# Projections inside the 3x3 conv, another turn of engines in the softmax steps, normalisation without the buffer ring

**Profile.** How to read it: one execution, slowest core, us unless ns; L and a number is a source line. 1 busy time by engine, 2 the same in 40 slices (tenths; PEclk the granted TensorE clock), 3 DMA queues, 4 the chain that set the end, 5 groups by cost and what they waited for, 6 DMA issues and landing times.

```text
span 3508.2 us, 61379 instructions
## 1 busy us (share of the span) xinstructions
PE 3112.1 (89%) x27308; PEld 1577.0 (45%) x27308; DVE 1896.2 (54%) x2463; ACT 1579.4 (45%) x1822; POOL 1159.3 (33%) x824
## 2 busy tenths in 40 slices
PE   4689988999999999999889899999999999988997
PEld 4434453454544544444444545345454444434453
DVE  5537465465645565364753646445553646527463
ACT  1316373173623555254741727326452446417272
POOL 1105261061512533143520616115341344215161
PEclk8889999999999999999999999999999999999998
DMA  4100000100010000100002000010001000000001
GB/s 140 66 25 28 28 8 19 75 2 28 14 60 28 1 28 25 49 28 18 11 25 75 2 28 11 33 58 2 28 22 52 28 1 28 25 36 17 1 8 42
DMA packets 35896, 105.61 MB, mean 30 GB/s; under 512 B 12976, under 2 KB 15024, under 8 KB 32944
## 3 DMA queue, kind: packets, MB, share of 16 engines
q1 hardware_dynamic: 35632, 101.69, 8.1%
HBM read 80.18 MB, written 21.50 MB: 29 GB/s over the span
## 4 chain that ended last, share of the span: by engine, by line
PE 63%; DVE 15%; ACT 8%; issue 7%; POOL 6%; DMA 1%; SPq 0%; POOLq 0%; ACTq 0%; DVEq 0%
PE ps_u L644 42%; PE ps_u L803 9%; DVE row_max L1158 5%; ACT wide L949 3%; PE ps_o L825 2%; PE ps_u L777 2%; DVE qk L1147 2%; POOL probs L1285 2%; PE ps_o L826 2%; PE ps_o L827 2%; ACT ps_u L949 2%; POOL wide L1265 1%; DVE wide L970 1%; PE ps_u L663 1%; DVE y_pad L1198 1%
## 5 line engine op out<-in xcount | busy, mean ns | idle before, releaser
L1285 POOL TENSOR_TENSOR probs<-wide,probs 128x1024 f16<-128x1024 f32 x336 | 721.9, 2148 | 682.8 <-ACT probs L953 669.5
L644 PE MATMUL ps_u<-y_pad,w_c 128*128 128x512 f16 x3456 | 790.1, 390 | 19.2 <-DVE y_pad L1198 19.2
L1158 DVE TENSOR_REDUCE row_max<-ps_u 128x2 f32<-128x1024 f32 x512 | 617.7, 1220 | 143.0 <-PE ps_u L777 143.0
L970 DVE SCALAR_TENSOR_TENSOR wide<-wide 128x512 f32<-128x512 f32 x256 | 187.0, 731 | 694.0 <-ACT wide L871 693.7
L644 PEld LDWEIGHTS ps_u<-y_pad,w_c 128*128 128x128 f16 x3456 | 339.7, 99 | 454.6 <-issue 49.2
L803 PE MATMUL ps_u<-qk 64*128 64x512 f16 x3072 | 422.4, 381 | 48.2 <-ACT shift_rows L941 19.6
L825 PE MATMUL ps_o<-v_ext,probs 128*128 128x65 f16 x4096 | 431.5, 193 | 30.8 <-POOL probs L1285 24.6
L825 PEld LDWEIGHTS ps_o<-v_ext,probs 128*128 128x128 f16 x4096 | 375.4, 96 | 181.2 <-issue 129.0
L870 ACT ACTIVATE wide<-ps_u,par_m_t 128x512 f32<-128x512 f32 x128 | 99.0, 773 | 750.7 <-PE ps_u L644 750.7
L826 PE MATMUL ps_o<-v_ext,probs 128*128 128x64 f16 x4096 | 429.1, 195 | 0.0
L827 PE MATMUL ps_o<-v_ext,probs 128*128 128x65 f16 x4096 | 426.5, 191 | 0.0
(11 more groups left out here) (178 smaller groups left out, 4007.5 us busy)
## 6 DMA issues: line engine op xcount, KB each, us to landing
w_c<-w_c_dram SPq DMA_DIRECT2D x15, 2304.0 KB, 8.8
xn<-in_x_dram SPq DMA_DIRECT2D x32, 512.0 KB, 5.7
o_nat<-in_x_dram SPq DMA_DIRECT2D x64, 256.0 KB, 2.7
out_dram<-qk SPq DMA_DIRECT2D x32, 512.0 KB, 2.6
w_c_dram<-w_c SPq DMA_DIRECT2D x2, 2304.0 KB, 7.9
qk<-in_L_conv_m_cv_w_dram SPq DMA_DIRECT2D x2, 1152.0 KB, 7.1
probs<-in_L_conv_m_cv_w_dram SPq DMA_DIRECT2D x2, 1152.0 KB, 10.8
probs<-in_L_conv_cv_w_dram SPq DMA_DIRECT2D x2, 1024.0 KB, 12.7
```

What stands on the lines that cost most here:

```text
L644: ins = e.matmul(o, lhsT, rhs, start=start and k == 0, stop=stop and k == len(pairs) - 1)
L970: e.scalar_tensor_tensor(yh, th, 1.0, yh, ALU.add, ALU.mult).then_inc(*dve_u.up(*tile))
L1158: e.reduce_max(row_max[:, g % 2, :, it, half], ps_u[:, use.slot:use.slot + 2, :], axis=AX.X).then_inc(*dve_max.up(i, b, g, half, it))
L1285: e.tensor_tensor(p_part(s, 1), wide[:, w.slot, :], p_part(s, 0), ALU.subtract).then_inc(*pool_lo.up("p", i, b, s))
```

**Timings so far.**

| | before |
|---|---|
| time, median of 3 runs | 3509.83 us (3509.13 to 3510.2) |
| profiled execution, time | 3509.95 us |
| profiled execution, span | 3508.2 us |
| granted TensorE clock, mean | 0.97 |
| PE (TensorE matmul) busy | 3112.1 us, 89% |
| DVE (VectorE) busy | 1896.2 us, 54% |
| ACT (ScalarE) busy | 1579.4 us, 45% |
| POOL (GpSimd) busy | 1159.3 us, 33% |
| chain of waits that ended last | PE 63%, DVE 15%, ACT 8%, issue 7%, POOL 6% |

**Task.**

```python
t = cbs(x, cv1_w, cv1_bn, 0)                      # x here is _gn(x): group norm, 32 groups
ys = [t[:, :C], t[:, C:]]                         # C = 256
for i in range(N):                                # N = 2 bottlenecks
    yi = ys[-1]
    z = cbs(yi, m_cv1_w[i], m_cv1_bn[i], 1)       # 3x3 conv, batch norm, silu
    z = bot_attention(z, m_qkv_w[i], m_rw[i], m_rh[i])
    z = jax.nn.silu(bn_eval(conv2d(z, m_cv2_w[i], 0), m_cv2_bn[i]))
    ys.append(yi + z)
return cbs(jnp.concatenate(ys, axis=1), cv2_w, cv2_bn, 0)

def bot_attention(x, qkv_w, rw, rh):              # 4 heads of 64, 1024 positions
    qkv = conv2d(x, qkv_w, 0).reshape(b, 3, HEADS, HD, hw)
    q, k, v = (qkv[:, 0], qkv[:, 1], qkv[:, 2])
    r = (rw + rh).reshape(1, HEADS, HD, hw)
    logits = jnp.einsum('bhdi,bhdj->bhij', q, k + r) * HD ** (-0.5)
    a = jax.nn.softmax(logits, axis=-1)
    out = jnp.einsum('bhij,bhdj->bhdi', a, v)
...
x = x + _L0_conv_ref(_gn(x), ...)
x = x + _L1_conv_ref(_gn(x), ...)                 # a masked 1x1 conv, 512 to 512
```

**Patch.** Three things. The first half's q and k of head pair 0 are projected between the conv tiles (0, 1) and (1, 1), four maxima are computed between the quarters of conv tile (1, 1), and the other projections are put in a new order, all of them ahead of the first step. From step 22 (`LAST_MAX`) on, where no maxima are left, even steps are cast and subtracted by GpSimd and odd steps are cast by ScalarE and subtracted by VectorE; before that the turn of three stays. The normalised map of layer 1 goes to `z` and to the last two tiles of `y_pad`, which are free then, in place of `wide`; VectorE's work on a cv1 tile is split in two steps (`cv1_out`, `cv1_lo`), and the four normalisations stand together ahead of the third tile's output on GpSimd.

```diff
--- before.py
+++ after.py
@@ -192,6 +192,13 @@
         def pad_view(t, part, r0, c0, rows):
             m = y_pad[:, t, part, :].rearrange("p (r c) -> p r c", c=WP)
             return m[:, r0:r0 + rows, c0:c0 + W]
+
+        normed = [z[:, t, :, :].rearrange("p s n -> p (s n)").bitcast(F32) for t in range(HT)]
+        normed += [y_pad[:, HT + t, :, :].rearrange("p s n -> p (s n)")[:, 0:2 * HW].bitcast(F32) for t in range(HT, 2 * HT)]
+
+        def normed_at(slot, t, w):
+
+            return wide[:, w.slot, :] if slot == 0 else normed[t]
 
         def y_half(t, part, n):
             if t < HT:
@@ -384,14 +391,14 @@
         GROUPS_OF = [(n, pair) for n in range(2) for pair in range(HT)]
         STEPS = len(GROUPS_OF) * JT
         MAX_AHEAD = 2
+        LAST_MAX = STEPS - JT - MAX_AHEAD
         NORM_PARTS = {(0, 0, 0): 1, (0, 0, 1): 0, (0, 1, 0): 1, (0, 1, 1): 1, (1, 0, 0): 1, (1, 0, 1): 1, (1, 1, 0): 2, (1, 1, 1): 0}
-        FIRST = (("q", 0, 0), ("k", 0, 0), ("k", 0, 1), ("q", 1, 0), ("k", 1, 0), ("v", 0), ("k", 1, 1), ("v", 1), ("v", 2))
-        MAXIMA_AFTER = (0, 0, 1, 1, 2, 1, 2, 1, 0)
-        LATER = {-1: ("q", 0, 1), 1: ("v", 3), 2: ("q", 1, 1)}
+        HALF_0 = (("q", 1, 0), ("k", 1, 0), ("v", 0), ("v", 1))
+        HALF_1 = ((("k", 0, 1), 0), (("v", 2), 1), (("k", 1, 1), 1), (("q", 0, 1), 2), (("q", 1, 1), 0))
 
         def way(s):
 
-            return (("scalar", "vector"), ("scalar", "pool"), ("pool", "pool"))[s % 3]
+            return (("scalar", "vector"), ("scalar", "pool"), ("pool", "pool"))[s % 3 if s < LAST_MAX else 2 - 2 * (s % 2)]
 
         def plan_maxima(i, b):
             for g, (n, pair) in enumerate(GROUPS_OF):
@@ -422,17 +429,6 @@
             if not conv_use:
                 conv_begin(i, b, 0, 0)
                 conv_begin(i, b, 1, 0)
-            for n in range(2):
-                for m in range(HT):
-                    if n == 1:
-                        conv_begin(i, b, m, n)
-                    banks.ends(conv_use[b, m, n], 3.9, 1.8)
-                    plan("conv_end", i, b, m, n, conv_use.pop((b, m, n)), wide_ring.take(("dve_lo", ("m1", i, b, m, n))))
-                    for _ in range(NORM_PARTS[b, n, m]):
-                        next(ahead, None)
-            if (i, b) != (B - 1, NB - 1):
-                plan("c3_load", i, b)
-
             maxima = plan_maxima(i, b)
 
             def piece(kind, *at):
@@ -442,13 +438,32 @@
                 else:
                     plan("project", *key, banks.take(2.6, 1.6, ("dve_lo", key)))
 
-            for at, count in zip(FIRST, MAXIMA_AFTER):
+            def conv_end(m, n):
+                banks.ends(conv_use[b, m, n], 3.9, 1.8)
+                plan("conv_end", i, b, m, n, conv_use.pop((b, m, n)), wide_ring.take(("dve_lo", ("m1", i, b, m, n))))
+                for _ in range(NORM_PARTS[b, n, m]):
+                    next(ahead, None)
+
+            conv_end(0, 0)
+            conv_end(1, 0)
+            conv_begin(i, b, 0, 1)
+            conv_end(0, 1)
+            piece("q", 0, 0)
+            piece("k", 0, 0)
+            for _ in plan_conv_begin(i, b, 1, 1):
+                next(maxima)
+            conv_end(1, 1)
+            if (i, b) != (B - 1, NB - 1):
+                plan("c3_load", i, b)
+            for at in HALF_0:
+                piece(*at)
+            for at, count in HALF_1:
                 piece(*at)
                 for _ in range(count):
                     next(maxima)
             next(maxima)
             plan_shift_row(i, b, 0)
-            piece(*LATER[-1])
+            piece("v", 3)
 
             o_uses, threads = {}, []
             begins = {JT * 2 + 6: lambda: plan_transpose(i, b, 0, 0), JT * 2 + 7: lambda: plan_transpose(i, b, 1, 0),
@@ -463,6 +478,7 @@
                 if jt == JT - 1:
                     plan("normalise", i, b, g)
 
+            late = None
             for s in range(STEPS):
                 if s >= LAG:
                     plan_av(s - LAG)
@@ -477,16 +493,14 @@
                 plan("logits", i, b, s, use, w)
                 if s % JT == JT - MAX_AHEAD and s // JT + 1 < len(GROUPS_OF):
                     plan_shift_row(i, b, s // JT + 1)
-                if s and way(s - 1)[1] == "vector":
-                    plan("p_lo", i, b, s - 1, before)
-                before = use
-                if s in LATER:
-                    piece(*LATER[s])
+                if late:
+                    plan("p_lo", *late)
+                late = None if w else (i, b, s, use)
                 if s in begins:
                     begins[s]()
                 for thread in threads:
                     next(thread, None)
-            assert way(STEPS - 1)[1] == "pool" and LAG == 4
+            assert LAG == 4
 
             if b + 1 < NB:
                 fill = chain(*(plan_conv_begin(i, b + 1, m, 0) for m in range(HT)))
@@ -532,7 +547,7 @@
                 plan_bottleneck(i, b, ahead)
             for m in range(CT):
                 cv2(i, m, 1)
-            tiles = []
+            tiles, outs = [], []
 
             def cv1_tile(count=1):
                 for _ in range(count if i + 1 < B else 0):
@@ -541,7 +556,15 @@
 
             def cv1_out(count=1):
                 for _ in range(count if i + 1 < B else 0):
-                    plan("cv1_out", *tiles.pop(0)[1:])
+                    outs.append(tiles.pop(0)[1:])
+                    plan("cv1_out", *outs[-1])
+
+            def cv1_lo(count=1):
+                for _ in range(count if i + 1 < B else 0):
+                    plan("cv1_lo", *outs.pop(0))
+
+            def norm(t):
+                plan("norm", i, 1, t, None)
 
             cv1 = plan_cv1(i + 1)
             plan("gn_stats", i, 1)
@@ -550,13 +573,21 @@
             cv1_out()
             cv1_tile()
             plan_gn(i, 1, "gn_var")
+            cv1_out()
+            cv1_lo(2)
+            for t in range(CT):
+                norm(t)
+                cv1_tile(t < CT - 1)
             cv1_out(2)
-            for t in range(CT):
-                plan("norm", i, 1, t, wide_ring.take(("dve_lo", ("norm", i, 1, t))))
-                cv1_tile()
+            cv1_lo()
+            cv1_tile()
+            cv1_lo()
+            cv1_out()
+            cv1_tile()
+            cv1_lo()
+            for _ in range(3):
                 cv1_out()
-            cv1_tile()
-            cv1_out()
+                cv1_lo()
             for m in range(CT):
                 for n in range(2):
                     plan("l1", i, m, n, banks.take(2.6, 1.0, ("dve_x1", ("l1", i, m, n))))
@@ -566,6 +597,7 @@
         for step in plan_cv1(0):
             plan(*step)
             plan("cv1_out", *step[1:])
+            plan("cv1_lo", *step[1:])
         for i in range(B):
             plan_image(i)
 
@@ -1122,11 +1154,13 @@
                     dst = (xn_parts, x1_parts)[slot]
                     e.wait_ge(*pool_norm.at(i, slot, t))
                     e.wait_ge(*act_cast.at("norm", i, slot, t))
-                    e.tensor_tensor(dst[:, t, 1, :], wide[:, w.slot, :], dst[:, t, 0, :], ALU.subtract).then_inc(*dve_lo.up("norm", i, slot, t))
+                    e.tensor_tensor(dst[:, t, 1, :], normed_at(slot, t, w), dst[:, t, 0, :], ALU.subtract).then_inc(*dve_lo.up("norm", i, slot, t))
                 elif kind == "cv1_out":
                     i, m, n, use, w = a
+                    silu_product(("cv1", i, m, n), w)
+                elif kind == "cv1_lo":
+                    i, m, n, use, w = a
                     tile = ("cv1", i, m, n)
-                    silu_product(tile, w)
                     e.wait_ge(*pool_hi.at(*tile))
                     e.tensor_tensor(y_half(m, 1, n), img(wide[:, w.slot, HALF:HW]), y_half(m, 0, n), ALU.subtract).then_inc(*dve_lo.up(*tile))
                 elif kind == "conv_end":
@@ -1261,8 +1295,9 @@
                 elif kind == "norm":
                     i, slot, t, w = a
                     e.wait_ge(*dve_small.at("gn_factors", i, slot))
-                    until_free(e, w)
-                    e.tensor_scalar(wide[:, w.slot, :], (xn, x1)[slot][:, t, :], gn[:, slot, 6, t:t + 1], gn[:, slot, 7, t:t + 1],
+                    if w:
+                        until_free(e, w)
+                    e.tensor_scalar(normed_at(slot, t, w), (xn, x1)[slot][:, t, :], gn[:, slot, 6, t:t + 1], gn[:, slot, 7, t:t + 1],
                                     ALU.mult, ALU.add).then_inc(*pool_norm.up(i, slot, t))
                 elif kind == "cv1_out":
                     i, m, n, use, w = a
```

**Estimate beforehand.** The prediction took TensorE, busy for 89% of the span, to bound the kernel, so only its waits could be won. Its terms, 57 + 35 + 13 = 105 us off 3510, gave 3405 us, range 3365 to 3455.

**Outcome.** Faster: a run takes 3.9% less time than it did.

| | before | changed |
|---|---|---|
| time, median | 3510.01 us (4 runs, 3509.13 to 3511.05) | 3375.13 us (4 runs, 3368.95 to 3379.28) |
| ratio | | 0.9614 (95%: 0.9598 to 0.9631) |
| span of the profiled execution | 3508.2 us | 3377.6 us |
| granted TensorE clock, mean | 0.970 | 0.972 |

The account below looks back on a forecast made before the run.

Parts of the forecast that it names:

- the three terms: TensorE's waits before layer 1, entering the attention and at its end: 57, 35 and 13 us off, 105 together.
- The way to the other side: Attention steps in turns: PSUM pairs held longer, casts piling up on ScalarE; 160 us of new wait, 3565 us.
- Normalisation: 57 us foreseen: Before the last 1x1 convolution: seven of TensorE's eight waits vanish, the longest stays; 68.1 - 11.2 = 57 us off.
- the 6.9 reckoned: Before the last 1x1 convolution: four normalisations on GpSimd at 1.73 us each take 6.9 us, under eight tiles of TensorE's work.
- Engines in turns: 13 us foreseen: End of the attention: GpSimd's work falls from 1.86 to 1.70 us a step; 13 of 24.6 us of waits off.
- New order: 35 us off foreseen: Entry into the attention: projecting the first half inside the conv hides its second half and moves four maxima; 35 us off.
- 35 of 49.4 us: Entry into the attention: of waits of 14.0 us for the conv's second half and 35.4 for row maxima, 35 off.
- the first steps of the attention, short of VectorE: Two pieces inside these steps move ahead, and the steps are short of VectorE then; no size given by itself.

**Why the prediction was right in its time and wrong in two of its parts.**

The prediction said 3405 us, between 3365 and 3455; 3375 us were measured. The direction and the bound were right: TensorE sets the time, and what it waits for could be won. Of the three terms one was nearly right. The other two missed in opposite directions, 67 us too little and 48 too much, and that they partly cancelled is luck. The way to the other side that the prediction feared, up to 160 us of new waits behind ScalarE and held PSUM pairs, did not come: with only the steps' engines changed, TensorE's one new kind of wait was for VectorE, 7.6 us in sixteen, and the last two groups of steps became shorter.

**The main cause of the 135 us.** Two parts made all of it, and both took work out of GpSimd's queue that stood ahead of what TensorE waited for. With only the steps' engines changed the kernel took 3430.3 us, 80.1 off 3510.4; with only the normalisation changed 3442.1 us, 68.3 off. With both and the old order of projections it took 3361.7 us. The new order then cost 13.4 us; alone it had made no clear difference (3508.4 us beside 3510.4).

**Normalisation: 57 us foreseen, 68.3 measured.** The mechanism was right: GpSimd's normalisations no longer stand in line behind the next image's tiles. With this part alone TensorE's wait before layer 1 fell from 68.1 to 14.0 us; the last image's 11.2 us stayed, and the seven others shrank to about 0.4 us each. The four normalisations take 8.4 us (1371.9 to 1380.3) and not the 6.9 reckoned, since beside VectorE's subtractions one takes up to 2.26 us. What was left out is that TensorE came out of each 8 us of idleness at half clock (granted 0.50 behind the wait of 8.12 us); layer 1's 96 matmuls took 22.5 us and now take 20.9.

**Engines in turns: 13 us foreseen, 80.1 measured.** The failed step divided GpSimd's work by the steps (1.86 us to 1.70) and took that for the price: 0.16 us in each of ten steps of sixteen passes are 26 us, and it counted half of them without a reason. GpSimd's work fell about so (by 29.8 us, from 1159.3 to 1129.5), but its average rate was not what TensorE waited for; the place of one piece of work in its queue was. The kernel before had GpSimd cast and subtract step 29 just when the first bottleneck's output, the next conv's input, was due on the same queue. With step 29 alone moved to ScalarE and VectorE, and nothing else, the kernel took 3455.5 us, 54.5 off. Three costs hung on it in the first bottleneck: 1.53 us of wait for the step's own low part, 2.40 for the late input, and the conv's 18 matmuls in 6.95 us where they take 4.13, 6.8 us together; that last group of steps became 6.7 us shorter. Of the 2.40 some 1.9 us are VectorE's own half of the input, which took 2.60 us beside GpSimd's subtraction of step 31 and takes 0.68 to 0.70 alone. The second bottleneck's last group became 2.4 us shorter, and 2.6 us an image went back at a lower clock in the stages behind. Most of the rest of the 80 us lies in the group of steps before, 1.3 us shorter in each of sixteen attentions: TensorE's waits for VectorE's `o_nat` there and in the last group fell from 24.1 to 4.2 us.

The profile of before had it in a line that the prediction did not use, eight waits of TensorE of 2.40 us for `y_pad`:

```profile
PE ps_u L644 <- DVE y_pad L1198: 19.2, 8, 2.4
```

The change touches neither the instruction that waited nor the one waited for, only the work that stands ahead of them.

**New order: 35 us off foreseen, 13.4 us on measured.** The 35 of 49.4 us were counted without a working. The failed step is that hiding the conv's second half was counted without asking what stands in ScalarE's queue ahead of the casts of q and k that the maxima need. There, in the second bottleneck, the next image's normalisation is: two copies that wait for GpSimd. It made seven waits of 3.36 us. Moving these copies ahead of the conv tile took the kernel to 3331.6 us, 43.6 less. That is 30.1 us faster than the old order with the copies in their old place, close to the 35, so the estimate of the gain seems fair, and a collision ate it; what moving the copies does with the old order was not run. The prediction had also feared the first steps of the attention, short of VectorE. That came, and is smaller: with the new order alone TensorE's waits ahead of these steps' logits rose by 8.4 us, from 24.6 to 33.0.

**Clock.** TensorE runs at one of its two levels, 2.4 GHz at a granted clock of 1.00 or 1.2 GHz, and after a wait it can stay at the lower for a while. The nine conv matmuls behind the 3.36 us wait took 4.02 us at a granted clock of 0.50, in place of 2.15. The Trainium skill, "TensorE: Matmul & The Clock Gate", section "What's actually happening", has a clock that is halved unless recent activity releases it; the trace agrees. In this kernel the clock raised the price of the waits taken out. The normalisation brought 68.3 us for 54.1 us of waits; of the 14 us above them, 7 x 1.64 = 11.5 lie inside layer 1. The earlier copies brought 43.6 us for waits of 23.5.

**What to carry to other kernels.**

When work moves between engines, list for each queue what else stands in it at that place, and above all what the next stage waits for: one cast and one subtraction on GpSimd at the end of each attention, in the first bottleneck right in front of the next conv's input, cost 54.5 us, where an even share of the ten steps' 80 us would be 8. When a consumer is moved earlier in a shared plan, look at what every engine between it and its producer has to do first: two copies on ScalarE cost 43.6 us. Price a wait of TensorE by the matmuls behind it too: at half clock they can nearly double it.

**What the runs showed of the hardware.**

The same wait does not always bring TensorE's clock down. Behind the wait of 3.36 us, with the same busy time around it, the granted clock over ten microseconds was 0.68 in all three passes shown of the changed kernel, and 0.68 in one and 1.00 in two of the kernel with the new order alone. What decides between the two was not found. Four executions of the changed kernel spread from 3368.95 us, at a mean granted clock of 0.978, to 3379.28 us at 0.972. So the parts of a change need not add up: the order alone made no clear difference (2.0 us faster, within the interval), and in company it was 13.4 us slower. In the traces most of that is the second bottleneck's conv and entry, 1.0 us longer alone (82.5 us, before 81.5) and 3.2 in company (84.4, without the order 81.2).

VectorE and GpSimd held each other up. Two lines of the kernel before, with the shortest, median and longest duration in ns:

```profile
L1198 DVE TENSOR_TENSOR y_pad<-wide,y_pad x64: 677/695/2608, 356.2 to 3439.6; 128x512 f16<-128x512 f32 x64
...
L1265 POOL TENSOR_SCALAR wide<-qk,gn x32: 1194/1728/2259, 589.1 to 3477.2; 128x1024 f32<-128x1024 f32 x32
```

VectorE's `y_pad` subtraction, with both inputs in SBUF, takes 0.68 to 0.70 us alone (48 cases) and took 2.60 beside GpSimd's subtraction (16 cases; one from 1603.41 to 1606.01, GpSimd's from 1603.34 to 1605.46). VectorE's subtraction of probabilities, with one input in PSUM, took 1.21 to 1.23 us in all 176 cases before the change, 112 of them beside GpSimd's subtraction. The other way round, GpSimd's normalisation takes 1.19 us with no such instruction of VectorE beside it, 1.73 beside a VectorE subtraction from SBUF of 0.69 us and 2.15 to 2.27 beside a longer one (1.23 us alone); the 1.73 us that the prediction reckoned with holds such a delay already. The Trainium skill, "SBUF — State Buffer", section "SBUF: two separate sides", calls the pair of ports that the two share an exclusive lock, which a VectorE instruction with two SBUF inputs needs as well against a GpSimd instruction that reads SBUF; the trace agrees, as VectorE ended 0.55 us after GpSimd, near its own 0.68. How much of the turns' gain comes from this was not measured apart.
